# Two chunks of keys in one values step of an audio tower's attention on eight cores

## The chip, the cores and the metric

The kernel runs on one Trainium2 chip, on eight NeuronCores that work side by side on a sample each and exchange nothing. The time is the device time of the slowest core in microseconds. Lower is better.

## The reference, cut to what matters

A sample is 128 channels by 750 time steps. An exponential smoothing in both directions and a projection make 750 tokens of 256 features. Then follow attention, a mixture of eight experts of which each token takes one, a second attention with rotated queries and keys, and a product of quantized values, each with a layer norm ahead and its input added. Both attentions are causal with 16 heads of 16 features:

```python
scores = jnp.einsum('bhqd,bhkd->bhqk', q, k) / math.sqrt(DH)
scores = jnp.where(causal, scores, -jnp.inf)
attn = jax.nn.softmax(scores, axis=-1)
out = jnp.einsum('bhqk,bhkd->bhqd', attn, v)
```

(This is the second; the first divides by the root of 256.)

## The kernel before, in words

The 750 tokens are six blocks of 125 (`TB`), and two blocks make a part of 250 (`TP`; `NP` = 3 parts `p`). The sixteen heads are four groups `g` of four. Queries, keys and values of a part come from projections (`qk`, `v`); queries and keys are split into three bf16 pieces each (`mid`, `low`), written to DRAM (`out`) and read back strip by strip into `qp` and `kp` (`strips`), both through SP's queue.

Attention has two passes. The search (`max`) multiplies queries with keys into three PSUM banks that rotate (`MBANKS`), and VectorE takes the maximum of each row (lines 1120 and 1123). When a round of heads is searched, its maxima are transposed (`shift`), copied out and sent by DMA into the last rows of `qp`. From then on `scores` (line 721) gives scores with the maximum already subtracted, transposed: the 125 keys of a block on the partitions, the queries of the heads in the columns. A chunk is one block of keys for the four heads of a group; it takes two steps of scores of 500 columns, or one where only half of the queries see the block. ScalarE exponentiates each step (line 909) from one of two PSUM banks (`SBANKS`) into `probs`, a ring of five chunks (`RING`). GpSimd zeroes what lies above the diagonal (line 1008). The step `values` (line 739) then adds a chunk's product with the values to `acc`: four matmuls in f32, which the profile counts as eight instructions, each head on 17 columns of the array of its own; the 17th gives the row sum. A group of heads has two, four or six chunks, by part. After the last, ScalarE copies `acc` out (`sums`), TensorE turns it back to tokens (`turn`) and VectorE divides by the row sums. There is a single `acc` bank, so the next group's first values wait for that copy.

What follows (`ao`, `wo`, norms, `logit`, `mask`, `w1`, `w2`, `qktok`) are the experts and the next layer's projections of a part; those of one part run beside the attention of the next.

The order of all of this is made ahead by a planner, `program()`: each step has a list of pairs of engine and estimated time (`WORK`) and a list of needs (`all_steps`). The planner walks through time; where several steps could begin on an engine at the earliest moment, the one with the longest way to the end goes first, with corrections by kind (`FIRST`). What comes out is a fixed list for each engine (`ORDER`), and each engine issues its instructions strictly in that order and waits on semaphores. So an instruction that waits holds back all behind it on its engine. A step of scores on ScalarE is kept back in the plan until the ring has a free place (`held`); on the chip that is the wait for `s_pv`, which counts the chunks whose values matmuls are done.

Of the kernel before, what the change touches and what calls it, by code (L numbers as in the profile page):

```python
# [21 lines left out]
ACT = mybir.ActivationFunctionType  # L22
# [7 lines left out]
NP = 3  # L30
# [4 lines left out]
NG = H // GH  # L35
# [39 lines left out]
KEYS = [[BP * p] + list(range(1)) * (p > 0) + [BP * p + 1] + list(range(1, BP * p)) for p in range(NP)]  # L75
# [4 lines left out]
ABANKS = 1  # L80
# [15 lines left out]
def queries_of(p, k):  # L96

    return TB if KEYS[p][k] == BP * p + 1 else TP


def diagonal(p, k):
    return KEYS[p][k] >= BP * p


def score_steps(layer, p, g, k):

    return [("scores", layer, p, g, k, half) for half in range(GH * queries_of(p, k) // 500)]
# [7 lines left out]
def max_work(layer, r, u):  # L115
# [13 lines left out]
    "mid": [("ACT", 0.55)], "low": [("DVE", 0.6)], "out": [("SP", 0.47)],  # L129
    "strips": [("SP", 0.47 * NSTRIP)],  # L130
    "v": [("PE", 0.95), ("ACT", 0.3)], "max": max_work, "shift": [("PE", 0.1), ("ACT", 0.2), ("SP", 0.47)],
    "scores": score_work, "values": lambda layer, p, g, k: [("PE", queries_of(p, k) / 600 + 0.08)], "sums": [("ACT", 0.3)],
    "turn": [("PE", 0.48), ("DVE", 0.6)], "ao": [("PE", 0.5), ("ACT", 0.5)], "wo": [("PE", 0.95), ("DVE", 0.35)],
    "logit": [("PE", 0.15), ("DVE", 1.2)], "mask": [("PE", 0.1), ("ACT", 0.3)], "w1": [("PE", 2.1), ("ACT", 1.2)],
    "w2": [("PE", 2.0), ("DVE", 0.35)], "qktok": [("PE", 1.85), ("DVE", 1.9)], "quant": [("DVE", 2.6)],
# [21 lines left out]
def all_steps():  # L157
# [3 lines left out]
    def add(s, *needs):  # L161
        steps[s] = needs
# [35 lines left out]
    def attention(layer):  # L198
        for r, (p, h0, nh) in enumerate(ROUNDS):
            for u in range(len(UNITS[r])):  # L200
                add(("max", layer, r, u), *[("strips", layer, w, p) for w in range(2)], ("prepare",))
            add(("shift", layer, r), ("max", layer, r, len(UNITS[r]) - 1))
        for p in range(NP):
            for g in range(NG):
                a = (layer * NP + p) * NG + g
                for k, kb in enumerate(KEYS[p]):
                    for s in score_steps(layer, p, g, k):
                        add(s, ("shift", layer, ROUND_OF[p, g]))
                    add(("values", layer, p, g, k), *score_steps(layer, p, g, k), ("v", layer, kb),
                        *[("sums",) + divmod((a - ABANKS) // NG, NP) + ((a - ABANKS) % NG,)] * (a >= ABANKS and k == 0))  # L210
                add(("sums", layer, p, g), ("values", layer, p, g, len(KEYS[p]) - 1),
                    *[("turn",) + divmod((a - 4) // NG, NP) + ((a - 4) % NG // 2,)] * (a >= 4))
            for pair in range(2):
                add(("turn", layer, p, pair), *[("sums", layer, p, 2 * pair + i) for i in range(2)])
# [29 lines left out]
def program():  # L244
# [11 lines left out]
    chunk_of, score_no = {}, {}  # L256
    for s in needs:
        if s[0] == "values":
            chunk_of[s[1:]] = len(chunk_of)
        if s[0] == "scores":  # L260
            score_no[s] = len(score_no)
    score_list, chunk_list = list(score_no), list(chunk_of)
# [22 lines left out]
    begun, ended = {s: [] for s in needs}, {}  # L285
# [35 lines left out]
    def held(s, i):  # L321
        if s[0] == "w1" and s[2] == 0 and len(begun["w1", s[1], 1]) < 1:
            return True
        if s[0] == "scores" and i == 1:
            n = chunk_of[s[1:5]] - RING
            return n >= 0 and ("values",) + chunk_list[n] not in ended
        return False

    while waiting:
# [8 lines left out]
        at, _, s, i, e = min((c for c in could if c[0] <= t0), key=lambda c: c[1])  # L338
# [14 lines left out]
STEPS = all_steps()  # L353
# [1 line left out]
PLACES = {s: (n % MBANKS, n // MBANKS) for n, s in enumerate(s for s in ORDER["PE"] if s[0] in SEARCH)}  # L355
PLACES |= {s: (MBANKS + n % DBANKS, n // DBANKS) for n, s in enumerate(s for s in ORDER["PE"] if s[0] in PRODUCTS)}
SCORES = {s: n for n, s in enumerate(s for s in STEPS if s[0] == "scores")}
CHUNKS = {s[1:]: n for n, s in enumerate(s for s in STEPS if s[0] == "values")}


def tower(nc, x, first, b_tok_in, wqvk_in, causal_in, misc_in, wo0_in, w1_in, w2_in, wqkv_in, wo1_in, rhs_in, out):
    ctx = ExitStack()
    with ctx:
# [248 lines left out]
        def _(pe):  # L612
# [109 lines left out]
                              qp[:, p, h, TP - nq:TP], start=True, stop=True, skip_group_check=True)  # L722
                last.then_inc(s_scores, 1)

            def values(s, layer, p, g, k):
                a = (layer * NP + p) * NG + g
                n = CHUNKS[s[1:]]
                nq, kb = queries_of(p, k), KEYS[p][k]
                if diagonal(p, k):
                    pe.wait_ge(s_masked, 2 * a + (kb - BP * p) + 1)  # L730
                else:
                    pe.wait_ge(s_exp, SCORES[score_steps(layer, p, g, k)[-1]] + 1)
                if k == 0:
                    if a == 0:
                        pe.wait_ge(s_zeroed, 1)

                    need(pe, s_osb, a - ABANKS + 1)
                for j in range(GH):
                    last = mm(acc[32 * j:32 * j + DH + 1, a % ABANKS, TP - nq:TP], va[layer][:, kb, g * GH + j, :],  # L739
                              probs[:, n % RING, j * nq:(j + 1) * nq], start=(k == 0), stop=False,  # L740
                              skip_group_check=True)
                last.then_inc(s_pv, 1)
# [106 lines left out]
        def _(act):  # L849
# [52 lines left out]
            def scores(s, layer, p, g, k, half):  # L902
                scale = (1.0 / 16.0, 0.25)[layer]
                n, chunk = SCORES[s], CHUNKS[layer, p, g, k]
                if half == 0:
# [6 lines left out]
            def sums(s, layer, p, g):  # L912
                a = (layer * NP + p) * NG + g
                act.wait_ge(s_pv, CHUNKS[layer, p, g, len(KEYS[p]) - 1] + 1)
                if a >= 4 and g % 2 == 0:
# [415 lines left out]
```

## Time and profile before

| | us |
|---|---|
| runs, median (lowest to highest of 3) | 352.52 (350.73 to 353.45) |
| span of the profiled execution, slowest core | 349.1 |
| spans of its eight cores | 340.7 to 349.1 |
| TensorE busy with matmuls | 263.7 |
| VectorE busy | 208.6 |
| ScalarE busy | 170.4 |

The span runs from the first to the last instruction of the profiled execution. That execution's own time isn't recorded beside it, so the median of the runs stands for it, 3.4 us above the span. Matmuls overlap in TensorE's pipeline, and an instruction's length is more than its share of a series: the distances between starts say more than the lengths.

### The profile page before, as it was taken

What the parts mean: (1) busy time and instruction counts of PE and PEld (TensorE: products, weight loads), DVE (VectorE), ACT (ScalarE), POOL (GpSimd) and SP (SyncE); (2) the same over time, 40 slices, a digit from 0 to 9 for tenths busy, and PEclk for the clock granted to TensorE, in tenths of its full rate; (3) what the DMA queues carried; (4) which work ended last, traced back from release to release, by engine and by line L of the source; (5) the groups of instructions that cost most, each with busy time, mean ns of one, the idle gap of its engine ahead of it and who ended that gap; (6) DMA issues with size and microseconds to landing.
All of it is one profiled execution on the core that took longest, in us unless ns stands there. A gap on an engine that the chain in (4) does not pass through costs nothing. (4 is left out here: it accounts for less than half of the span.)

```text
span 349.1 us, 5930 instructions; the slowest of 8 cores (340.7 to 349.1 us)
## 1 busy us (share of the span) xinstructions
PE 263.7 (76%) x2146; PEld 185.8 (53%) x2146; DVE 208.6 (60%) x640; ACT 170.4 (49%) x318; POOL 61.5 (18%) x132
## 2 busy tenths in 40 slices
PE   0406855737999999999988689499957999897721
PEld 0204745626666687674654668475635666463401
DVE  5444342735787795777166455458943989991041
ACT  9404440004585778663871252264652666674310
POOL 8014000202322321120021100122210130211010
PEclk9965996956999999999999689659996999996865
DMA  7950298986000000000068139300490000002000
GB/s 141 241 188 5 91 143 166 205 119 76 4 2 3 3 2 2 2 4 1 0 114 133 21 104 129 36 2 0 130 135 7 3 0 3 4 0 61 1 0 29
DMA packets 15208, 20.13 MB, mean 58 GB/s; under 512 B 2147, under 2 KB 12366, under 8 KB 15179
## 3 DMA queue, kind: packets, MB, share of 16 engines
q1 hardware_dynamic: 15179, 19.75, 30.5%
q8 instruction: 17, 0.28, 0.4%
q14 instruction: 12, 0.10, 0.1%
HBM read 14.23 MB, written 5.38 MB: 56 GB/s over the span
## 5 line engine op out<-in xcount | busy, mean ns | idle before, releaser
L909 ACT ACTIVATE probs<-st 125x500 f32<-125x500 f32 x168 | 91.9, 586 | 53.0 <-PE st L721 50.5
L1120 DVE CUSTOM_DVE_ANT_0 aside<-bank,causal 125x500 bf16<-125x500 f32 (+1 forms) x128 | 75.1, 608 | 24.3 <-PE bank L693 23.2
L693 PE MATMUL bank<-kp,qp 96*125 96x250 bf16 (+1 forms) x384 | 71.9, 286 | 22.7 <-DMA kp<-spread 22.3
L721 PE MATMUL st<-qp,kp 99*125 99x250 bf16 (+1 forms) x384 | 66.6, 282 | 11.7 <-DMA qp<-mt 8.6
L693 PEld LDWEIGHTS bank<-kp,qp 96*125 96x125 bf16 x384 | 50.3, 155 | 37.7 <-DMA kp<-spread 23.9
L1123 DVE TENSOR_REDUCE mx<-bank 125x1 f32<-125x250 f32 (+2 forms) x88 | 41.6, 483 | 30.8 <-PE bank L697 17.8
L1008 POOL TENSOR_SCALAR_AFFINE_SELECT probs<-probs 125x500 f32<-125x500 f32 x48 | 30.9, 646 | 153.9 <-ACT probs L909 153.6
L721 PEld LDWEIGHTS st<-qp,kp 99*125 99x125 bf16 x384 | 42.1, 147 | 28.6 <-ACT probs L909 11.0
L739 PE MATMUL acc<-probs,va 125*17 125x250 f32 (+1 forms) x768 | 53.4, 371 | 2.1 <-ACT probs L909 1.3
L865 ACT ACTIVATE xn<-res,offset,rstd 125x256 f32<-125x256 f32 x24 | 13.0, 592 | 25.7 <-POOL offset L999 25.5
L739 PEld LDWEIGHTS acc<-probs,va 125*17 125x17 f32 x768 | 15.2, 98 | 19.0 <-issue 10.2
L637 PE MATMUL bank<-w_first,hidden 128*125 128x256 f32 x12 | 5.8, 655 | 22.1 <-DVE hidden L1037 12.5
L858 ACT ACTIVATE os<-acc 128x250 f32<-128x250 f32 x24 | 9.1, 380 | 20.4 <-PE acc L739 20.4
L1093 DVE TENSOR_TENSOR rest<-bank,parts 128x500 f32<-128x500 f32 x12 | 8.0, 675 | 18.4 <-ACT parts L858 17.6
L858 ACT ACTIVATE va<-bank 125x256 f32<-125x256 f32 x12 | 4.6, 384 | 28.2 <-PE bank L628 28.2
L858 ACT ACTIVATE xt<-bank 128x500 f32<-128x500 f32 (+1 forms) x21 | 12.4, 588 | 9.0 <-PE bank L620 5.3
L637 PEld LDWEIGHTS bank<-w_first,hidden 128*125 128x125 f32 x12 | 3.7, 325 | 23.5 <-issue 12.5
L994 POOL TENSOR_SCALAR veps<-mv 125x2 f32<-125x2 f32 x15 | 3.4, 223 | 71.6 <-DVE mv L1080 71.3
L1085 DVE TENSOR_TENSOR res<-bank,res 125x256 f32<-125x256 f32 x18 | 7.6, 422 | 12.6 <-PE bank L628 7.2
L628 PE MATMUL bank<-w_o,xt 128*125 128x256 f32 x48 | 14.1, 426 | 1.3 <-ACT xt L858 0.7
L653 PE MATMUL bank<-xt,w_qvk 128*128 128x250 f32 x48 | 12.7, 425 | 1.9 <-DVE rest L1093 1.9
L858 ACT ACTIVATE parts<-bank 128x500 bf16<-128x500 f32 x12 | 7.0, 584 | 13.2 <-PE bank L661 8.0
(128 smaller groups left out, 366.0 us busy)
## 6 DMA issues: line engine op xcount, KB each, us to landing
spread<-parts SPq DMA_DIRECT2D x12, 375.0 KB, 3.6
qp<-spread SPq DMA_DIRECT2D x36, 125.0 KB, 4.5
kp<-spread SPq DMA_DIRECT2D x36, 125.0 KB, 6.7
w<-in_w SPq DMA_DIRECT2D x2, 512.0 KB, 14.8
w_qvk<-in_wqvk SPq DMA_DIRECT2D x1, 768.0 KB, 13.5
w_qkv<-in_wqkv SPq DMA_DIRECT2D x1, 768.0 KB, 16.5
out<-res SPq DMA_DIRECT2D x3, 250.0 KB
w_o<-in_wo SPq DMA_DIRECT2D x2, 256.0 KB, 15.8
```

Source lines behind the costliest of these rows:

```text
L628: last = mm(o[0:TB, 0:D], xt[:, c, t * TB:(t + 1) * TB], weights[:, c], start=(c == 0), stop=(c == KC - 1))
L637: last = mm(o[0:TB, j * D:(j + 1) * D], fwd[:, t * TB:(t + 1) * TB], w_tok, start=True, stop=True)
L653: last = mm(o[:, c * TP:(c + 1) * TP], w_qvk[:, k, col:col + 128], xt[:, k, tokens(p)], start=(k == 0), stop=(k == KC - 1))
L693: last = mm(o[0:TB, j * n + k:j * n + k + w], qp[0:KROWS, p, h0 + j, i % BP * TB:(i % BP + 1) * TB], kp[layer][0:KROWS, (k0 + k) // TP, h0 ...
L721: last = mm(st[n % SBANKS][0:TB, j * nq:(j + 1) * nq], kp[layer][:, kb // BP, h, kb % BP * TB:(kb % BP + 1) * TB], qp[:, p, h, TP - nq:TP] ...
L739: last = mm(acc[32 * j:32 * j + DH + 1, a % ABANKS, TP - nq:TP], va[layer][:, kb, g * GH + j, :], probs[:, n % RING, j * nq:(j + 1) * nq], ...
L858: return nc.scalar.activation(o, i, ACT.Copy)
L865: last = nc.scalar.activation(dst[:, t, :], src[:, t, :], ACT.Identity, bias=offset[:, t:t + 1], scale=rstd[:, t:t + 1])
L909: nc.scalar.activation(probs[:, chunk % RING, half * 500:(half + 1) * 500], st[n % SBANKS][0:TB, 0:500], ACT.Exp, scale=scale).then_inc(s_ ...
L1008: g.affine_select(out=o, in_=o, compare_op=ALU.is_ge, fill=0.0, base=0, pattern=[[0, GH], [1, TB]], channel_multiplier=-1).then_inc(s_mask ...
L1120: ins = v.tensor_tensor_reduce(masked[:, (layer * NUNITS + FIRST_UNIT[r] + u) % ASIDE, 0:n], o[0:TB, 0:n], causal[:, T - n:T], 1.0, NEG, A ...
L1123: ins = v.tensor_reduce(to, o[0:TB, 0:nh * n].rearrange("p (h t) -> p h t", h=nh), AX.X, ALU.max)
```

## The change

A step of `values` takes two chunks that follow each other in the group's order. It first waits for the probabilities of both, then issues the four matmuls of the first and the four of the second. The matmuls, the ring, the counting of chunks in `s_pv` and the number of instructions stay as they were. In the planner's list a group has one, two or three values steps in place of two, four or six; each needs the scores of both chunks and the values of both blocks. Its estimated time on TensorE is the two chunks' columns divided by 600 plus 0.27 (before: a chunk's columns divided by 600 plus 0.08, for each), and a chunk's place in the ring is free when the pair that held it is done.

```diff
--- before.py
+++ after.py
@@ -129,7 +129,7 @@
     "mid": [("ACT", 0.55)], "low": [("DVE", 0.6)], "out": [("SP", 0.47)],
     "strips": [("SP", 0.47 * NSTRIP)],
     "v": [("PE", 0.95), ("ACT", 0.3)], "max": max_work, "shift": [("PE", 0.1), ("ACT", 0.2), ("SP", 0.47)],
-    "scores": score_work, "values": lambda layer, p, g, k: [("PE", queries_of(p, k) / 600 + 0.08)], "sums": [("ACT", 0.3)],
+    "scores": score_work, "values": lambda layer, p, g, j: [("PE", sum(queries_of(p, 2 * j + i) for i in range(2)) / 600 + 0.27)], "sums": [("ACT", 0.3)],
     "turn": [("PE", 0.48), ("DVE", 0.6)], "ao": [("PE", 0.5), ("ACT", 0.5)], "wo": [("PE", 0.95), ("DVE", 0.35)],
     "logit": [("PE", 0.15), ("DVE", 1.2)], "mask": [("PE", 0.1), ("ACT", 0.3)], "w1": [("PE", 2.1), ("ACT", 1.2)],
     "w2": [("PE", 2.0), ("DVE", 0.35)], "qktok": [("PE", 1.85), ("DVE", 1.9)], "quant": [("DVE", 2.6)],
@@ -203,12 +203,13 @@
         for p in range(NP):
             for g in range(NG):
                 a = (layer * NP + p) * NG + g
-                for k, kb in enumerate(KEYS[p]):
-                    for s in score_steps(layer, p, g, k):
+                for j in range(len(KEYS[p]) // 2):
+                    both = [s for k in (2 * j, 2 * j + 1) for s in score_steps(layer, p, g, k)]
+                    for s in both:
                         add(s, ("shift", layer, ROUND_OF[p, g]))
-                    add(("values", layer, p, g, k), *score_steps(layer, p, g, k), ("v", layer, kb),
-                        *[("sums",) + divmod((a - ABANKS) // NG, NP) + ((a - ABANKS) % NG,)] * (a >= ABANKS and k == 0))
-                add(("sums", layer, p, g), ("values", layer, p, g, len(KEYS[p]) - 1),
+                    add(("values", layer, p, g, j), *both, *[("v", layer, KEYS[p][k]) for k in (2 * j, 2 * j + 1)],
+                        *[("sums",) + divmod((a - ABANKS) // NG, NP) + ((a - ABANKS) % NG,)] * (a >= ABANKS and j == 0))
+                add(("sums", layer, p, g), ("values", layer, p, g, len(KEYS[p]) // 2 - 1),
                     *[("turn",) + divmod((a - 4) // NG, NP) + ((a - 4) % NG // 2,)] * (a >= 4))
             for pair in range(2):
                 add(("turn", layer, p, pair), *[("sums", layer, p, 2 * pair + i) for i in range(2)])
@@ -256,7 +257,8 @@
     chunk_of, score_no = {}, {}
     for s in needs:
         if s[0] == "values":
-            chunk_of[s[1:]] = len(chunk_of)
+            for i in range(2):
+                chunk_of[(*s[1:4], 2 * s[4] + i)] = len(chunk_of)
         if s[0] == "scores":
             score_no[s] = len(score_no)
     score_list, chunk_list = list(score_no), list(chunk_of)
@@ -323,7 +325,7 @@
             return True
         if s[0] == "scores" and i == 1:
             n = chunk_of[s[1:5]] - RING
-            return n >= 0 and ("values",) + chunk_list[n] not in ended
+            return n >= 0 and ("values", *chunk_list[n][:3], chunk_list[n][3] // 2) not in ended
         return False
 
     while waiting:
@@ -355,7 +357,7 @@
 PLACES = {s: (n % MBANKS, n // MBANKS) for n, s in enumerate(s for s in ORDER["PE"] if s[0] in SEARCH)}
 PLACES |= {s: (MBANKS + n % DBANKS, n // DBANKS) for n, s in enumerate(s for s in ORDER["PE"] if s[0] in PRODUCTS)}
 SCORES = {s: n for n, s in enumerate(s for s in STEPS if s[0] == "scores")}
-CHUNKS = {s[1:]: n for n, s in enumerate(s for s in STEPS if s[0] == "values")}
+CHUNKS = {(*s[1:4], 2 * s[4] + i): 2 * n + i for n, s in enumerate(s for s in STEPS if s[0] == "values") for i in range(2)}
 
 
 def tower(nc, x, first, b_tok_in, wqvk_in, causal_in, misc_in, wo0_in, w1_in, w2_in, wqkv_in, wo1_in, rhs_in, out):
@@ -722,14 +724,25 @@
                               qp[:, p, h, TP - nq:TP], start=True, stop=True, skip_group_check=True)
                 last.then_inc(s_scores, 1)
 
-            def values(s, layer, p, g, k):
+            def values(s, layer, p, g, pair):
+
+                for k in (2 * pair, 2 * pair + 1):
+                    await_probs(layer, p, g, k)
+                for k in (2 * pair, 2 * pair + 1):
+                    sum_values(layer, p, g, k)
+
+            def await_probs(layer, p, g, k):
                 a = (layer * NP + p) * NG + g
-                n = CHUNKS[s[1:]]
-                nq, kb = queries_of(p, k), KEYS[p][k]
+                kb = KEYS[p][k]
                 if diagonal(p, k):
                     pe.wait_ge(s_masked, 2 * a + (kb - BP * p) + 1)
                 else:
                     pe.wait_ge(s_exp, SCORES[score_steps(layer, p, g, k)[-1]] + 1)
+
+            def sum_values(layer, p, g, k):
+                a = (layer * NP + p) * NG + g
+                n = CHUNKS[layer, p, g, k]
+                nq, kb = queries_of(p, k), KEYS[p][k]
                 if k == 0:
                     if a == 0:
                         pe.wait_ge(s_zeroed, 1)
```

## Rows read from the trace of the kernel before

**Rows 1.** The page: head, busy time by engine, one group of instructions
```profile
span 349.1 us, 5930 instructions; the slowest of 8 cores (340.7 to 349.1 us)
...
PE 263.7 (76%) x2146; PEld 185.8 (53%) x2146; DVE 208.6 (60%) x640; ACT 170.4 (49%) x318; POOL 61.5 (18%) x132
...
L1120 DVE CUSTOM_DVE_ANT_0 aside<-bank,causal 125x500 bf16<-125x500 f32 (+1 forms) x128 | 75.1, 608 | 24.3 <-PE bank L693 23.2
```

**Rows 2.** Busy time by stage, slowest core; columns in the first line
```profile
core 7: us, PE busy (x) PEld busy (x) DVE busy (x) ACT busy (x) POOL busy (x), PEclk, DMA share, GB/s
84.00:178.00 94.00, 91.50 (x863) 63.54 (x865) 66.68 (x239) 64.81 (x129) 20.95 (x44) 1.00 0.02 6
222.00:264.00 42.00, 34.35 (x276) 24.91 (x277) 28.61 (x90) 22.85 (x46) 9.37 (x16) 0.83 0.34 57
264.00:314.00 50.00, 47.90 (x484) 30.97 (x482) 43.56 (x152) 30.49 (x63) 9.06 (x18) 0.95 0.01 2
314.00:327.00 13.00, 10.33 (x88) 4.43 (x81) 1.55 (x4) 7.20 (x15) 1.27 (x2) 0.74 0.14 42
```

**Rows 3.** TensorE's timeline: start, length, line, tiles, shapes, [idle before it]
```profile
241.82 0.59 PE L661 MATMUL bank<-w_first,qr 125*128 125x125 f32 x4
...
263.65 0.78 PE L693 MATMUL bank<-kp,qp 96*125 96x250 bf16 x3 [5.18 <-DMA kp<-spread]
264.37 3.12 PE L739 MATMUL acc<-probs,va 125*17 125x250 f32 x32
```

**Rows 4.** TensorE's timeline: first and last values runs of 73, a projection
```profile
84.65 0.62 PE L739 MATMUL acc<-probs,va 125*17 125x250 f32 x8
...
177.00 0.65 PE L661 MATMUL bank<-w_first,qr 125*128 125x125 f32 x4
...
325.01 0.62 PE L739 MATMUL acc<-probs,va 125*17 125x250 f32 x8
325.82 0.62 PE L739 MATMUL acc<-probs,va 125*17 125x250 f32 x8 [0.19 <-ACT probs L909]
```

**Rows 5.** TensorE's timeline, 98.9 to 106.2
```profile
98.92 0.38 PE L721 MATMUL st<-qp,kp 99*125 99x250 bf16 x2
99.23 0.62 PE L739 MATMUL acc<-probs,va 125*17 125x250 f32 x8
99.77 0.43 PE L721 MATMUL st<-qp,kp 99*125 99x250 bf16 x2
100.04 0.38 PE L693 MATMUL bank<-kp,qp 96*125 96x250 bf16 x2
100.26 0.38 PE L721 MATMUL st<-qp,kp 99*125 99x250 bf16 x2
100.48 0.48 PE L693 MATMUL bank<-kp,qp 96*125 96x250 bf16 x3
100.89 0.41 PE L739 MATMUL acc<-probs,va 125*17 125x125 f32 x8
101.23 0.43 PE L721 MATMUL st<-qp,kp 99*125 99x250 bf16 x2
...
104.55 1.67 PE L739 MATMUL acc<-probs,va 125*17 125x250 f32 x32
106.15 1.13 PE L628 MATMUL bank<-w_o,xt 128*125 128x256 f32 x4
```

**Rows 6.** VectorE's waits, 264 to 314: total us, times, longest
```profile
DVE mx L1123 <- PE bank L693: 10.0, 3, 6.4
```

**Rows 7.** ScalarE's timeline, around 129.5 and 257
```profile
129.53 1.07 ACT L909 ACTIVATE probs<-st 125x500 f32<-125x500 f32 x2 [0.69 <-PE acc L739]
...
257.23 1.05 ACT L909 ACTIVATE probs<-st 125x500 f32<-125x500 f32 x2
```

**Rows 8.** VectorE's timeline, 177.8 to 180.8
```profile
177.82 0.65 DVE L1209 TENSOR_REDUCE r_abs<-rhs_t 128x2 f32<-128x512 f32 x1
...
180.76 0.67 DVE L1093 TENSOR_TENSOR rest<-bank,parts 128x500 f32<-128x500 f32 x1
```

## Prediction

> **What bounds the kernel now.** I read the page's totals first, then busy time by stage, then TensorE's instructions in order of time, then the waits of VectorE and the places where ScalarE and VectorE are late.
>
> The span of the slowest core is 349.1 us and TensorE is the busiest engine in it, 76% [rows 1]. The median of the runs is 352.52, so 3.4 us lie around the span; I take them as fixed, and add every saving to 352.5. The share of 76% is a mean over very different stages [rows 2]. From 84 to 178 (attention of layer 0, with the experts of its first tokens between) TensorE is busy 91.5 of 94.0 us at granted clock 1.00, VectorE 66.7, ScalarE 64.8: TensorE sets the length. From 222 to 264 it is busy 34.4 of 42.0, and the stage ends in a wait of 5.18 us for the keys' transfers [rows 3]. From 264 to 314 TensorE is busy 47.9 and VectorE 43.6 of 50.0: two engines near their limit. The tail from 314 to 327 is a chain of scores, exponentials and values at a mean clock of 0.74. What follows, 327 to the end, holds no values steps.
>
> The values matmuls stand in TensorE's order as runs between other work. Reading its timeline from the first at 84.65 to the last, which begins at 325.01 [rows 4], I count 73 runs for 96 chunks: 58 of one chunk, 11 of two, 4 of four. By stretch: 35 runs with 45 chunks before 177; 2 with 3 chunks up to 182; 10 with 12 from 225 to 258; 22 with 30 from 264 to 315; 4 with 6 in the tail.
>
> **What a run costs beside its chunks.** From the start of a one-chunk run of 250 queries to the start of what follows is 0.54 us (99.23 to 99.77); one chunk of 125 queries takes 0.34 (100.89 to 101.23); a run of four, three of 250 and one of 125, takes 1.60 (104.55 to 106.15) [rows 5]. With a cost f per run and c per 250 queries, c + f = 0.54 and c/2 + f = 0.34 give c = 0.40, f = 0.14; the run of four then comes to 1.54, and with c = 0.42, f = 0.13 to 1.60. I take f = 0.13. Entering costs too: two score matmuls ahead of a search take 0.22 (100.26 to 100.48), ahead of values 0.31 (98.92 to 99.23), so 0.09 more. Leaving costs again where scores follow: 0.27 (99.77 to 100.04) in place of 0.22, so 0.05. A run that disappears gives back 0.22 to 0.27 us of TensorE's time at full clock; I take 0.24.
>
> **The change part by part.** The instructions are the same: 768 values matmuls with their weight loads, the same exponentials, masks and copies. Each two chunks now make one step, so there are at most 48 runs, at least 25 fewer. The order of all engines is made anew by the greedy planner; I cost the grouping first and the order as a rival.
>
> Layer 0, before 177: 45 chunks make 22 or 23 pairs, so 35 runs become 22: 13 x 0.24 = 3.1 us. Nothing covers it: TensorE idles 2.5 of 94 us here, and the experts of the first tokens, up to the keys that layer 1 waits for (the transposes at 177.00 [rows 4]), are queued among these steps. I take all of it (bounds 13 x 0.22 = 2.9 and 13 x 0.27 = 3.5; below that if the order changes). From 177 to 182, 2 runs stay 2.
>
> Layer 1, 225 to 258: 10 runs become 6, worth 4 x 0.24 = 1.0 us; but all that is ready ahead of the wait of 5.18 us ends in that wait. The last transposes that feed those transfers begin at 241.82 [rows 3], and only two of the runs lie before them, which become one: 0.2 us.
>
> Layer 1, 264 to 314: 22 runs become 15: 7 x 0.24 = 1.7 us. VectorE has 43.6 of 50 us of work here and its only large wait, 10.0 us in three with one of 6.4, is for search results [rows 6], most of it behind the late transfers at the start. So it can follow TensorE only in part. I take half, 0.8 us (bounds 0 and 1.7).
>
> Tail: 4 runs become 3, 0.24 to 0.48 us for the lower clock; I take 0.3. Against it, the last chunk's matmuls start at 325.82 after 0.19 us of waiting for probabilities, and the chunk before ran from 325.01 [rows 4]. As a pair both start at 325.82, and a chunk of 0.42 us moves onto the chain. The tail loses 0.1.
>
> The added wait. TensorE is served in order; a pair waits for both chunks' probabilities, and whatever is queued behind it waits too. I compared, for all 96 chunks, the end of the exponential or mask with the start of the matmuls: the second chunk of a pair was ready before its present place every time, by 0.05 us at the least. So if the first sinks to the second's place, no new wait arises on TensorE. The first chunk's place in the ring of five is freed later, though, and ScalarE is in order as well: an exponential that waits for the ring holds back score banks, transposed copies and sums. Among the odd-numbered chunks, whose ring place now comes free only with a whole pair, only three exponentials start before that would be so; the largest, at 129.53 after a wait of 0.69 us [rows 7], would start 0.84 later, the others 0.24 and 0.05. I take 0.2, since TensorE has other work (bounds 0 and 1.1).
>
> Sum: -3.1 - 0.2 - 0.8 + 0.1 + 0.2 = -3.8, so **352.5 - 3.8 = 348.7 us**. All 25 runs at 0.27, with neither loss, would give 345.8; the layer-0 part at half and nothing in layer 1 gives 351.3. The forecast's own range is 345.8 to 351.3.
>
> **The rivals.**
> 1. TensorE isn't the limit that its busy time suggests, and saved time becomes waiting. Then 352.5. For it: busy time contains pipelined overlap, and VectorE, 43.6 of 50 us in the search of layer 1, has little room [rows 2]. Against it: the starts in layer 0 follow each other as the shapes alone would set them [rows 5]. The Trainium skill, in Perfetto Trace Analysis, section Identifying the Most-Contended Engine, has a rule that speaks for this rival: matmul busy time is no good measure of headroom, the share of weight loads is, set beside the occupancy of the other engines. By that rule VectorE, 60% against 53% of weight loads, is the most contended, and the change leaves 352.5; the trace doesn't bear the rule out in layer 0, where VectorE idles 27 us of 94 [rows 2]. Chance 0.2.
> 2. The new order, not the grouping, decides. Two places in this order lose time. The four chunks issued at 264.37 take 3.12 us [rows 3]; their last exponentials ended at 258.28 [rows 7], but they stand behind two search steps that wait for the keys. And VectorE begins the preparation of the last weights at 177.82, and takes up the remainder of the keys, transposed at 177.00, only at 180.76 [rows 8]. If the planner puts the chunks ahead of the search, they hide in the wait and 3.1 more is won: 345.6. It may also make another such place. Chance of the better order 0.17.
> 3. Slower: VectorE starves of search banks between 264 and 314. A search keeps three banks; at 608 ns a reduction [rows 1] full banks feed VectorE for 1.8 us. A pair of full chunks holds TensorE 0.84 + 0.24 = 1.1 us without a break, and with the four score steps that it needs, 0.88, some 2.0 if the planner lets them stand together; today one chunk and two score steps hold it 0.42 + 0.24 + 0.44 = 1.1. If banks are then only partly full, each of 15 pairs costs VectorE up to 0.5: 7.5 us lost where 0.8 was to be won, so 348.7 + 0.8 + 7.5 = 357.0. It eats the rest of the gain, 3.0 us, at 0.2 us a pair and passes 1% at 0.43. For it: VectorE's load there. Against it: the order sets searches between the scores, so a stretch without a search is seldom that long. Chance 0.13.
> That the matmuls don't come together can't be, since one step issues both.
>
> **How the numbers follow.** The forecast has 0.45, the rivals 0.2, 0.17 and 0.13, and 0.05 is left for another order that loses. A measurement of this kernel can tell about 1%, 3.5 us, from no change, so faster means under 349.0. The forecast lies close to that line: 0.29 of its 0.45 falls below, 0.16 within. With rival 2 (0.17) and 0.02 of the rest, faster has 0.48; with rival 1 (0.2) and 0.02, the same has 0.38; slower is 0.14. The range for 8 in 10 runs from 344.0, below rival 2, to 354.5, and leaves out most of rival 3.
>
> **What would show it.** Right: at most 48 runs, one-pair runs of two full chunks taking about 0.97 us and mixed ones about 0.76; the granted clock from 84 on still 1.00; the projections of layer 1 that stand at 177 some 3 us earlier; the last shift of a search some 4 us earlier. Wrong: TensorE waiting for probabilities inside 84 to 178, ScalarE waiting for values matmuls, VectorE waiting for search banks after 264, or longer waits for the keys ahead of layer 1's searches, which would mean that the order moved the critical projections.

## The result and the profile after

The changed kernel takes 359.22 us (median of 4 runs, 356.25 to 360.59), beside 351.62 for the kernel before on the same chip: a ratio of 1.0207, 95% interval 1.0158 to 1.0257. It is slower, by 1.6 to 2.6%; the forecast was 348.7 us, and the range ended at 354.5. Some executions are slow, whatever the kernel, and all ratios leave those out; the profiles of e8_last_alone and e14_after_split below fell into such executions, so no time is read from them.

The page of the changed kernel, lines that answer to [rows 1]: span, busy time, VectorE's dearest group, and the values matmuls.

```profile
span 358.9 us, 5957 instructions; the slowest of 8 cores (343.5 to 358.9 us)
...
PE 263.6 (73%) x2146; PEld 190.0 (53%) x2146; DVE 207.8 (58%) x640; ACT 170.3 (47%) x318; POOL 61.9 (17%) x132
...
L1133 DVE CUSTOM_DVE_ANT_0 aside<-bank,causal 125x500 bf16<-125x500 f32 (+1 forms) x128 | 75.1, 608 | 25.3 <-PE bank L695 24.7
...
L752 PE MATMUL acc<-probs,va 125*17 125x250 f32 (+1 forms) x768 | 48.4, 374 | 5.4 <-ACT probs L922 4.9
```

The same group of values matmuls in the kernel before:

```profile
L739 PE MATMUL acc<-probs,va 125*17 125x250 f32 (+1 forms) x768 | 53.4, 371 | 2.1 <-ACT probs L909 1.3
```

The numbers of matmuls, weight loads, and instructions of VectorE and ScalarE are as before. The values matmuls are busy 5.0 us less (48.4 for 53.4), and TensorE waits ahead of them for 5.4 us in place of 2.1. The stages, columns as in [rows 2]:

```profile
core 6: us, PE busy (x) PEld busy (x) DVE busy (x) ACT busy (x) POOL busy (x), PEclk, DMA share, GB/s
84.00:178.00 94.00, 91.87 (x858) 67.47 (x862) 69.28 (x250) 64.64 (x129) 22.71 (x47) 0.97 0.04 6
222.00:264.00 42.00, 35.60 (x281) 25.20 (x279) 28.55 (x91) 21.45 (x43) 9.67 (x16) 0.90 0.33 54
264.00:314.00 50.00, 41.07 (x409) 27.66 (x409) 38.45 (x132) 26.23 (x54) 7.82 (x16) 0.93 0.05 10
314.00:327.00 13.00, 10.65 (x91) 6.11 (x91) 5.87 (x22) 7.68 (x16) 1.68 (x3) 0.87 0.08 21
```

Layer 0 is as full as it was (its clock is 0.97, since the first scores come at 83.99, behind a wait of 6.31 us, where the lower level was still granted). From 264 to 314 TensorE has fallen from 47.9 to 41.1 us of 50; 2.6 us of that are the wait for the keys, which ends at 266.64 here and ended at 263.65 before. Its timeline (start, length, line, shapes, [idle before]), answering to [rows 3 to 5]:

```profile
101.51 1.04 PE L752 MATMUL acc<-probs,va 125*17 125x250 f32 x16
102.48 0.43 PE L723 MATMUL st<-qp,kp 99*125 99x250 bf16 x2
...
103.95 0.83 PE L752 MATMUL acc<-probs,va 125*17 125x125 f32 x16
104.71 0.43 PE L723 MATMUL st<-qp,kp 99*125 99x250 bf16 x2
...
266.64 0.78 PE L695 MATMUL bank<-kp,qp 96*125 96x250 bf16 x3 [6.32 <-DMA kp<-spread]
...
299.28 1.04 PE L752 MATMUL acc<-probs,va 125*17 125x250 f32 x16 [1.09 <-ACT probs L922]
...
333.04 1.87 PE L752 MATMUL acc<-probs,va 125*17 125x250 f32 x16 [1.09 <-ACT probs L922]
```

A pair of full chunks takes 0.97 us and a mixed pair 0.76, as worked out; there are 47 runs of values in place of 73. New are the waits of 1.09 us ahead of a pair.

**Where the time went.** The start of a step differs from core to core, so the milestones below are means over the eight cores of one profiled execution each (us from the span's start; each the start of the named TensorE step). The first two columns are before and after; the others belong to experiments below.

| step on TensorE | before | after | e9 | e13 | e10 |
|---|---|---|---|---|---|
| last shift of layer 0 | 160.5 | 166.2 | 164.8 | 169.9 | 161.0 |
| transposes of the first keys of layer 1 | 176.9 | 170.4 | 172.9 | 177.4 | 177.4 |
| first search of layer 1 | 194.8 | 194.4 | 192.1 | 196.5 | 195.4 |
| search of the last part begins | 261.5 | 259.6 | 255.8 | 260.7 | 262.0 |
| last shift of layer 1 | 310.7 | 314.0 | 306.5 | 310.8 | 316.1 |
| end, mean core | 346.5 | 350.0 | 343.7 | 348.7 | 351.5 |
| end, slowest core | 349.1 | 358.9 | 347.6 | 355.8 | 359.0 |

The changed kernel is 6.5 us ahead at the key transposes that layer 1 waits for, but only 0.4 at the first search behind them, and 1.9 when the search of the last part begins. It then takes 54.4 us to the last shift (314.0 - 259.6) where 49.2 were needed, and loses 5.2. TensorE's busy time in that stretch is nearly the same (47.5 us in the mean, before 47.1); its idle time is 6.9 for 2.1. The tail is the same. So beside the kernel before, the loss of the mean core lies in one stretch, as waiting. By rounds of that search, on the slowest core, before and then after:

```profile
263.65:277.26 13.61, 13.61 (x125) 9.14 (x126) 9.37 (x34) 6.11 (x12) 1.59 (x3) 0.82 0.01 1
277.26:288.89 11.63, 11.09 (x119) 7.03 (x118) 10.28 (x37) 7.83 (x18) 3.57 (x8) 1.00 0.01 2
288.89:301.82 12.93, 12.32 (x123) 8.14 (x124) 12.17 (x44) 8.28 (x18) 2.62 (x6) 1.00 0.01 2
301.82:313.15 11.33, 10.38 (x112) 6.60 (x107) 10.89 (x40) 7.55 (x15) 1.27 (x2) 1.00 0.01 2
sum 49.50, PE 47.40 PEld 30.91 DVE 42.72 ACT 29.77 POOL 9.06; mean PE 11.85 PEld 7.73 DVE 10.68 ACT 7.44 POOL 2.27
```

```profile
266.64:284.20 17.56, 16.79 (x157) 10.73 (x158) 13.27 (x45) 10.07 (x20) 3.77 (x8) 0.86 0.01 2
284.20:296.00 11.80, 9.85 (x97) 7.36 (x93) 9.90 (x35) 5.50 (x12) 1.41 (x3) 1.00 0.08 22
296.00:310.25 14.25, 11.90 (x139) 7.61 (x140) 11.90 (x43) 9.82 (x20) 2.63 (x6) 1.00 0.01 2
310.25:322.09 11.84, 9.93 (x86) 6.39 (x82) 9.23 (x33) 5.33 (x11) 1.28 (x2) 0.86 0.08 24
```

Each line ends with a shift. The four of after add up to 55.45 us, with 48.47 of TensorE and 44.31 of VectorE: TensorE idles 7.0 us in place of 2.1, VectorE 11.1 in place of 6.8. The first round takes 3.95 us more, 3.2 of them TensorE's busy time, since 157 matmuls stand in it in place of 125. The three others have 322 in place of 354, and still take 37.9 us in place of 35.9, for TensorE now idles in them (6.2 us, before 2.1). Its waits in the stretch after the keys are there, and VectorE's (columns as in [rows 6]):

```profile
PE acc L752 <- ACT probs L922: 2.6, 3, 1.1
PE st L723 <- ACT probs L922: 1.4, 4, 0.5
PE st L723 <- DMA qp<-mt: 1.0, 1, 1.0
```

```profile
DVE mx L1136 <- PE bank L695: 10.6, 4, 7.2
DVE aside L1133 <- PE bank L695: 2.8, 2, 1.9
```

Before, the first kind and the last had:

```profile
PE acc L739 <- ACT probs L909: 0.7, 1, 0.7
DVE aside L1120 <- PE bank L693: 0.4, 2, 0.2
```

### The profile page after: what moved, and what is told of

Read it like the earlier page. It is cut to its first block and busy times, and to the rows that moved or that the text cites. A ratio compares the mean times of both kernels' runs of the same rounds, so it can differ in the third digit from the quotient of the medians.

```text
span 358.9 us, 5957 instructions; the slowest of 8 cores (343.5 to 358.9 us)
## 1 busy us (share of the span) xinstructions
PE 263.6 (73%) x2146; PEld 190.0 (53%) x2146; DVE 207.8 (58%) x640; ACT 170.3 (47%) x318; POOL 61.9 (17%) x132
## 5 line engine op out<-in xcount | busy, mean ns | idle before, releaser
L695 PE MATMUL bank<-kp,qp 96*125 96x250 bf16 (+1 forms) x384 | 70.8, 285 | 28.7 <-DMA kp<-spread 26.8
L1133 DVE CUSTOM_DVE_ANT_0 aside<-bank,causal 125x500 bf16<-125x500 f32 (+1 forms) x128 | 75.1, 608 | 25.3 <-PE bank L695 24.7
L723 PE MATMUL st<-qp,kp 99*125 99x250 bf16 (+1 forms) x384 | 63.1, 274 | 12.5 <-DMA qp<-mt 7.3
L695 PEld LDWEIGHTS bank<-kp,qp 96*125 96x125 bf16 x384 | 49.3, 152 | 41.5 <-DMA kp<-spread 28.0
L723 PEld LDWEIGHTS st<-qp,kp 99*125 99x125 bf16 x384 | 39.7, 141 | 30.0 <-ACT probs L922 13.8
L752 PE MATMUL acc<-probs,va 125*17 125x250 f32 (+1 forms) x768 | 48.4, 374 | 5.4 <-ACT probs L922 4.9
L752 PEld LDWEIGHTS acc<-probs,va 125*17 125x17 f32 x768 | 18.5, 100 | 21.9 <-issue 10.0
L630 PE MATMUL bank<-w_o,xt 128*125 128x256 f32 x48 | 15.2, 455 | 1.7 <-DVE xn L1209 1.0
L810 PE MATMUL bank<-w,hidden 128*125 128x256 f32 x48 | 14.4, 451 | 0.1
```

Source lines behind the costliest of these rows:

```text
L630: last = mm(o[0:TB, 0:D], xt[:, c, t * TB:(t + 1) * TB], weights[:, c], start=(c == 0), stop=(c == KC - 1))
L695: last = mm(o[0:TB, j * n + k:j * n + k + w], qp[0:KROWS, p, h0 + j, i % BP * TB:(i % BP + 1) * TB], kp[layer][0:KROWS, (k0 + k) // TP, h0 ...
L723: last = mm(st[n % SBANKS][0:TB, j * nq:(j + 1) * nq], kp[layer][:, kb // BP, h, kb % BP * TB:(kb % BP + 1) * TB], qp[:, p, h, TP - nq:TP] ...
L810: mm(o[0:TB, 0:D], ghid[p % 2][:, m, j * TB:(j + 1) * TB], w_2[:, m, :], start=(m == 0), stop=False)
L1133: ins = v.tensor_tensor_reduce(masked[:, (layer * NUNITS + FIRST_UNIT[r] + u) % ASIDE, 0:n], o[0:TB, 0:n], causal[:, T - n:T], 1.0, NEG, A ...
```

## The experiments

All ratios are to the kernel before, measured beside each experiment, with the 95% interval. Us from a ratio take 352 us as the whole.

**Joining in the old order.** First the grouping alone. The order of before stays, and the first chunk of each pair moves to the second's place on TensorE.

```diff
+ORDER["PE"] = [s for s in ORDER["PE"] if s[0] != "values" or s[4] % 2 == 1]
...
+                for c in (k - 1, k):
+                    await_probs(layer, p, g, c)
+                for c in (k - 1, k):
+                    sum_values(layer, p, g, c)
```

> The order of the kernel before on every engine, and only this changed in it: the first chunk of each pair is taken out of its place on TensorE and issued together with the second, behind the waits for both. Theory O (the grouping gains as reckoned, and the loss comes from the new order that the planner makes with the larger step): faster than before by some 1.1%, ratio 0.985 to 0.995. Theory W (a step that waits for two chunks' probabilities holds TensorE back by more than its 25 saved runs give, in any order): ratio 1.00 or above, and TensorE's waits for probabilities rise by 3 us or more over those of before.

Measured: 1.0128 (1.0077 to 1.0179). The runs of values fell to 44, and still it lost. One pair shows what can happen. Before:

```profile
279.25 0.65 PE L721 MATMUL st<-qp,kp 99*125 99x250 bf16 x4
279.82 0.41 PE L739 MATMUL acc<-probs,va 125*17 125x125 f32 x8
280.16 0.59 PE L693 MATMUL bank<-kp,qp 96*125 96x250 bf16 x4
280.89 0.62 PE L739 MATMUL acc<-probs,va 125*17 125x250 f32 x8
281.44 0.32 PE L693 MATMUL bank<-kp,qp 96*125 96x250 bf16 x1
```

The same steps joined in e1_sunk:

```profile
282.90 0.65 PE L722 MATMUL st<-qp,kp 99*125 99x250 bf16 x4
283.38 0.54 PE L694 MATMUL bank<-kp,qp 96*125 96x250 bf16 x4
284.63 0.83 PE L751 MATMUL acc<-probs,va 125*17 125x125 f32 x16 [0.71 <-ACT probs L921]
285.39 0.38 PE L694 MATMUL bank<-kp,qp 96*125 96x250 bf16 x2
```

Before, the second chunk's exponential ended at 280.84, 0.05 us ahead of its matmuls. With the first chunk gone from ahead of the search step, TensorE reaches the pair sooner than that, and waits 0.71 us. From the scores to the start of what follows the values 2.49 us pass, where 2.19 did. Two more kernels split this case, with the same edit for a chosen set of pairs: e5_late_pairs joins the 25 whose second chunk had less than 0.70 us to spare (or whose chunks stood together already), e7_early_pairs the 23 others.

> The order of the kernel before; only the 25 pairs are joined at the second chunk's place that e7 leaves alone: those whose second chunk had its probabilities less than 0.70 us before its turn, and those that already stood together. Theory S (a joined pair reaches its turn 0.42 + 0.22 us sooner than the second chunk did, so it waits wherever the second chunk had less than 0.64 us to spare; summed over the kernel before that is 5.0 us): all of e1's loss is here, ratio 1.008 to 1.018. Theory P (TensorE isn't the limit anywhere, so joining is worth nothing and what is lost is the filling of waits, all over): about half of e1's loss, ratio 1.000 to 1.007.

> The order of the kernel before; only 23 pairs are joined at the second chunk's place, those that stood apart and whose second chunk had its probabilities at least 0.70 us before its turn. Everything else is as before. Theory S: no wait is added and 23 runs go, some 16 of them in layer 0, so most of the forecast gain appears, ratio 0.985 to 0.994. Theory P: the time that TensorE saves becomes waiting for maxima, exponentials and transfers, ratio 0.997 to 1.005.

Measured: 1.0078 (1.0031 to 1.0125) and 1.0066 (1.0022 to 1.0110). The first lies between the ranges of the two theories, and its interval covers parts of both. The second speaks against the theory of the lost slack: pairs with time to spare gained nothing either. In the profile of e7_early_pairs, from the first scores to the key transposes, TensorE is busy 1.4 us less than before in the mean and idle 1.4 us more (3.9 for 2.5). e15_first_sunk, later, joined only layer 0 in the old order:

> The order of before, with the 24 pairs of layer 0 joined at the second chunk's place and layer 1 as it was. If joining layer 0 pays with any order, 0.99, as in e9_pairs_first. If the saved time of an order that was made for single chunks turns into waits, as in e1_sunk, 1.00 to 1.01.

Measured: 1.0034 (0.9985 to 1.0083), and the last shift of layer 0 at 161.0 us in the mean, beside 160.5. From the first scores to the key transposes TensorE is busy 93.2 us for 95.1, and idle 4.2 for 2.5. In an order made for single chunks, joining gives nothing back, even where TensorE is full: what it saves turns into waiting.

**Is TensorE the limit in layer 0?** e6_short_values keeps order and runs of before and shortens matmuls; it leaves half of the queries of layer 0's wide chunks, a group's first apart, out of the sums.

```diff
-                    last = mm(acc[32 * j:32 * j + DH + 1, a % ABANKS, TP - nq:TP], ...
+                    short = TB if layer == 0 and k > 0 else nq
+                    last = mm(acc[32 * j:32 * j + DH + 1, a % ABANKS, TP - short:TP], ...
```

> The kernel before, but in layer 0 every chunk of 250 queries other than a group's first is summed for 125 of them only (those sums are left out of the output). 24 chunks by 0.21 us, 5.0 us of TensorE's time in the attention of layer 0 gone, with no change of order or waits. If TensorE sets the length there, as the prediction had it: the transposes of layer 1's keys, at 177 in the kernel before, come 4 to 5 us earlier against the first scores, ratio 0.985 to 0.990. If the search on VectorE and the exponentials set it as much (theory P): 0 to 2 us earlier, ratio 0.995 to 1.003.

Measured: 0.9883 (0.9817 to 0.9949). Of 5.0 us of TensorE's time about 4.1 came back (0.0117 x 352; by the interval 1.8 to 6.4), and in the profiles the mean core ends 3.7 us sooner. The other sign came in part only: the key transposes come 2.5 us earlier against the first scores, where 4 to 5 were expected. TensorE is the main limit there, when no wait is made in exchange.

**The pair's two waits.** e2_own_wait takes the changed kernel and lets each chunk wait for its own probabilities only (await_probs and sum_values in one loop).

> The changed kernel with its order, but inside a values step each chunk waits for its own probabilities only, so the first chunk's matmuls can run while the second's are awaited. Theory W: most of the loss goes, ratio to the kernel before at or below 1.008, and the waits of TensorE for probabilities ahead of values in the search of layer 1 fall from 2.6 us to about 1. Theory O: little changes, ratio 1.015 to 1.021.

Measured: 1.0146 (1.0057 to 1.0234). The ratio alone doesn't decide, since its interval overlaps that of the changed kernel and reaches below 1.008. The profiles do: TensorE's waits ahead of values in the last search fall from 2.6 to 0.8 us in the mean, those ahead of scores rise from 1.3 to 1.8, and the stretch still takes 53.5 us. The double wait is at most a small part of what costs.

**The planner's price.** These change a number in the planner's list, the time beside the columns, here called the price. e3_singles_cost and e11_singles_011 are the kernel before, with a chunk's 0.08 raised; nothing that the chip executes changes but the order. e4_pairs_016 and e12_pairs_022 are the changed kernel with a pair's 0.27 lowered.

```diff
-"values": lambda layer, p, g, k: [("PE", queries_of(p, k) / 600 + 0.08)]
+"values": lambda layer, p, g, k: [("PE", queries_of(p, k) / 600 + 0.135)]
```

> The kernel before with one chunk a step, and only the planner's estimate of a values step raised from 0.08 to 0.135 beside the columns, which is half of the 0.27 of the pair. So two steps are planned to take as long as a pair is in the changed kernel, and the order is made anew. If the estimate alone makes the worse order: ratio 1.010 to 1.025, as the changed kernel. If the size of the step makes it, or theory W holds: 0.995 to 1.005.

> The changed kernel with the planner's estimate of a pair lowered from 0.27 to 0.16 beside the columns, the sum of two old steps. The step is as before, the order another one. Theory O: the time moves with the order, by 0.5% or more from the changed kernel's 1.021, in either direction. Theory W: it stays between 1.016 and 1.026.

> The kernel before with single chunks, and only their price in the planner raised from 0.08 to 0.11; nothing that a chip executes changes but the order. At 0.135 the order alone cost 2.1%. If the planner's result scatters from order to order, this ratio falls anywhere from 1.00 to 1.02. If a higher price of values steadily makes a worse order, it lies between, near 1.01.

> The changed kernel with 0.22 for a pair's price beside its columns, between 0.16 (ratio 1.003) and 0.27 (1.021). If a higher price steadily makes a worse order: near 1.012. If orders scatter: anywhere from 1.00 to 1.03. In either case, by the theory that pairs cost in the last search, that stretch takes 53 to 55 us.

| | price | ratio | last search, mean core, us |
|---|---|---|---|
| before | 0.08 a chunk | 1 | 49.2 |
| e11_singles_011 | 0.11 a chunk | 1.0080 (1.0036 to 1.0124) | 53.4 |
| e3_singles_cost | 0.135 a chunk | 1.0212 (1.0160 to 1.0265) | 49.5 |
| e4_pairs_016 | 0.16 a pair | 1.0033 (0.9990 to 1.0076) | 54.0 |
| e12_pairs_022 | 0.22 a pair | 1.0122 (1.0061 to 1.0183) | 55.8 |
| after | 0.27 a pair | 1.0207 (1.0158 to 1.0257) | 54.4 |

The order alone moves the time by 2%. The change made two edits at once: 0.16 a pair is what two single chunks were priced before, and 0.27 is twice 0.135. The table takes them apart. At the old price, pairs in place of single chunks make no difference clear of noise (1.0033; a gain in layer 0 and a loss in layer 1, as two runs below show). At the higher price they make none either (1.0207 beside 1.0212). Between the prices lie 1.7% for pairs and 2.1% for single chunks. In both forms a higher price went with a longer time, three points each; that is an observation about this planner, not explained here, and e8_last_alone below doesn't fit it.

The last search is long with every order made for pairs, and with one made for single chunks. So it isn't the whole account: e4_pairs_016 takes as long there as the changed kernel, but comes to it at 254.5 us in the mean, 7.0 before the kernel before and 5.1 before the changed one.

**Which layer?** e8_last_alone kept the planner's pairs but left the last two chunks of every group single, to see whether a group's end is the place.

> The changed kernel's planner and steps, but the last two chunks of every group are steps of their own, and each chunk is estimated at 0.08 beside its columns, as in e4. If the loss in the last search (49.2 us from the third round's first search to the last shift in the kernel before, 54.4 changed, 53.9 in e4) comes from the last pair of a group, behind whose wait nothing else is ready: 49 to 51 us there, and ratio 0.985 to 1.000. If it comes from the planner's order as a whole: 53 us or more there, and ratio 1.003 or above.

Measured: 1.0205 (1.0107 to 1.0303). It isn't, or not alone. A chunk has the same price here as in e4_pairs_016, which was at 1.0033: an order can lose as much with no change in a chunk's price. Then pairs in one layer only, through the planner, 0.08 a chunk everywhere; e9_pairs_first has them in layer 0, e10_pairs_second in layer 1.

```diff
+TOGETHER = [[[(k, k + 1) for k in range(0, len(ks), 2)] if layer in (0,) else [(k,) for k in range(len(ks))] for ks in KEYS]
+            for layer in range(2)]
...
-                for j in range(len(KEYS[p]) // 2):
+                for j, ks in enumerate(TOGETHER[layer][p]):
```

> Layer 0 in pairs and layer 1 in single chunks, both through the planner, a chunk priced at 0.08 everywhere (a pair at 0.16, as in e4_pairs_016). If the pairs cost about 4.5 us in the search stretch of layer 1, as the runs with the planner's pairs showed (53.5 to 55.4 us against 49.2 to 49.5 with single chunks), and the order of e4_pairs_016 reached that stretch some 7 us sooner because of its layer 0, this kernel keeps the second without the first: ratio 0.98 to 0.99 and a search stretch of 49 to 50 us. If the order of a whole run is what matters, and the grouping of a layer says nothing on its own, the ratio is anywhere between 0.99 and 1.02, with no tie between layer and loss.

> The mirror of e9_pairs_first: single chunks in layer 0 and pairs in layer 1, 0.08 a chunk. The planner leaves the order up to the end of layer 0 nearly as it was before. If pairs cost in the search stretch of layer 1: the stretch takes 53 to 55 us and the ratio is 1.01 to 1.015. If not: 1.00.

Measured: e9_pairs_first 0.9907 (0.9869 to 0.9945), faster than both kernels; e10_pairs_second 1.0212 (1.0157 to 1.0268). TensorE's order in e10 is that of the kernel before for the first 347 of its steps, up to behind the first shift of layer 1. In the table of milestones e10 follows the kernel before to within 0.6 us until the last search begins, and there needs 54.1 us in place of 49.2. e9 needs 50.7. Up to step 322, behind layer 0, e9 and e4_pairs_016 have the same order on TensorE; what follows, with pairs in e4, costs 1.3%.

**The joining or the order?** Two kernels keep the planner's order for pairs and take the joining away: the first chunk is issued up to four TensorE steps sooner, where its probabilities were there on all eight cores. e13_first_split does it to 20 pairs of e9_pairs_first, e14_after_split to 44 of the changed kernel.

```diff
+AHEAD = {(0, 0, 0, 0): 4, (0, 0, 2, 0): 4, (0, 1, 0, 0): 4,
...
+for pair, n in AHEAD.items():
+    i = ORDER["PE"].index(("values", *pair))
+    ORDER["PE"][i] = ("values", *pair, 1)
+    ORDER["PE"].insert(i - n, ("values", *pair, 0))
```

> The order of e9_pairs_first, but the first chunk of 20 of its 24 pairs is issued two to four TensorE steps sooner, where the trace of e9_pairs_first had its probabilities ready on all eight cores; 20 runs of values more. If the joining is what gained in layer 0 (the theory of the saved time), about 20 x 0.24 = 4.8 us come back: ratio 1.00 to 1.005. If the order gained and the joining is worth nothing, the ratio stays at 0.99.

> The order of the changed kernel, with the first chunk of 44 of its 48 pairs issued up to four TensorE steps sooner, where its probabilities were ready on all eight cores. If the joined step holds TensorE's queue up and so costs, the ratio falls from 1.021 to 1.01 or less. If the order built around the pairs costs, it stays at 1.02, or rises by the 44 runs of values that are back: up to 1.04 if all of them counted.

Measured: 1.0053 (0.9999 to 1.0107) and 1.0440 (1.0361 to 1.0518). The first two runs below are pairs of e9_pairs_first; the four after them are the same chunks, apart, in e13_first_split:

```profile
99.90 1.04 PE L755 MATMUL acc<-probs,va 125*17 125x250 f32 x16
100.86 0.43 PE L726 MATMUL st<-qp,kp 99*125 99x250 bf16 x2
...
102.33 0.83 PE L755 MATMUL acc<-probs,va 125*17 125x125 f32 x16
103.09 0.43 PE L726 MATMUL st<-qp,kp 99*125 99x250 bf16 x2
```

```profile
102.94 0.62 PE L761 MATMUL acc<-probs,va 125*17 125x250 f32 x8
103.48 0.44 PE L731 MATMUL st<-qp,kp 99*125 99x125 bf16 x4
...
104.50 0.62 PE L761 MATMUL acc<-probs,va 125*17 125x250 f32 x8
105.05 0.43 PE L731 MATMUL st<-qp,kp 99*125 99x250 bf16 x2
...
105.62 0.41 PE L761 MATMUL acc<-probs,va 125*17 125x125 f32 x8
105.97 0.43 PE L731 MATMUL st<-qp,kp 99*125 99x250 bf16 x2
...
106.97 0.62 PE L761 MATMUL acc<-probs,va 125*17 125x250 f32 x8
107.52 0.43 PE L731 MATMUL st<-qp,kp 99*125 99x250 bf16 x2
```

By starts, 0.96 against 0.54 + 0.55, and 0.76 against 0.35 + 0.55: 0.13 and 0.14 us saved inside each pair, before what entering and leaving cost the neighbours. e13 has 78 runs of values where e9 has 60. Of these 18 more runs 16 stand ahead of the last shift of layer 0, which comes 5.1 us later; the first search of layer 1, behind all 18, comes 4.4 us later (0.24 each), the end 5.0. The ratios say the same: 0.0146 x 352 = 5.1 us. A moved chunk could also have cost by new waits, as in e1_sunk. It didn't: from the first scores to the key transposes TensorE is idle 3.9 us in e13 and 3.8 in e9, and busy 93.4 and 89.1. In the changed kernel the splits bring 38 runs back (85 for 47) and cost 0.0233 x 352 = 8.2 us, 0.22 each; that rests on two executions, and the two intervals leave some 3 us either way. So joining saves about what was forecast, once the order around it was made for pairs, and the loss of the changed kernel is in its order: with the joining taken out it stands at 4.4%. The split places were not planned anew, so that 4.4% is what this order costs as it stands, not what the best order for single chunks around it would.

**A price lower still, in layer 0 alone.** e16_first_012 is e9_pairs_first with 0.12 for a pair.

> e9_pairs_first with a pair of layer 0 priced at 0.12 beside its columns in place of 0.16; layer 1 as there. If a lower price makes a better order, as 0.27, 0.22 and 0.16 did for pairs in both layers, 0.985. If orders scatter, anywhere from 0.985 to 1.01.

Measured: 0.9930 (0.9890 to 0.9970), no different from e9_pairs_first. Its order on TensorE differs from that of e9 in 16 of 572 places, so this says little on the price.

## Why the prediction was wrong

**What bounds the kernel: right in the main for layer 0.** e6_short_values gave back 4.1 of 5.0 us and e13_first_split took 5.1. This speaks against rival 1, though in the old order saved time did become waiting. By the rule of the Trainium skill that stood beside it (Perfetto Trace Analysis, section Identifying the Most-Contended Engine) VectorE is the most contended, and e6_short_values, which lightens only TensorE's matmuls, would have stayed at 1.00; 0.9883 was measured.

**What a run costs: right within the noise.** 0.24 us were forecast; 0.28 and 0.22 come out of the ratios of the two splits, 0.97 and 0.76 for the two kinds of pair. The 3.4 us that the prediction put around the span are 1.7 in every execution where both are on record; as a constant of the sum that changes no saving.

**The first step that failed** is in the paragraph on the added wait: "So if the first sinks to the second's place, no new wait arises on TensorE." The second chunk's time to spare was read at the place where it stood. But when the first chunk leaves its earlier place, everything up to the second comes sooner by that chunk's own time, about 0.42 us and the run's 0.22. A second chunk with less than 0.64 us to spare can then wait. The chunk shown under e1_sunk had 0.05 us, the least that was cited, and there 0.71 us of waiting came of it. The saved time can only be kept if ready work fills the gap; in e15_first_sunk TensorE had 1.9 us less work up to the key transposes, and 1.7 us more idle time. e7_early_pairs, where every pair had time enough, shows that this isn't the whole: what it won went into idle time too, and no single wait could be shown to hold the loss. This step accounts for the old order with pairs, not for the measured time, since the changed kernel has an order of its own.

**The second step that failed, and the one that decided: "I cost the grouping first and the order as a rival."** The sum has no term for the new order, and none for the higher price that made it. In the old order the grouping is worth nothing or less; in the planner's it is worth about its 0.24 a run, but the order comes with it. The higher price alone, with single chunks, gave 1.0212; the grouping at the old price, in the order that comes of it, 1.0033. Rival 2 had the mechanism and the wrong sign: a chance of 0.17 for the better order, 0.05 for a worse one. Two of the prediction's signs of being wrong came: longer waits for the keys ahead of the first search of layer 1, and VectorE waiting for search banks.

**Layer 0, -3.1:** the step was about right in size, in the order of e9_pairs_first: 4.0 us ahead at the key transposes, 2.7 at the first search of layer 1 and 5.7 when the last search begins. In the changed kernel all but 0.4 us was lost by that first search. Its 6.5 us at the key transposes are a place in the order: they stand right behind the queries' (170.0 and 170.4 us in the mean), where before 7.1 us lay between (169.8 and 176.9). So the transfers of both follow each other closely: those of the queries are issued at 180.6 (before 178.2), those of the keys at 183.4 (before 187.0), and the search starts 11.0 us after the latter, where it was 7.8. TensorE's wait for keys ahead of it grew from 3.8 to 5.7 us in the mean. **225 to 258, -0.2:** from that first search to the last one 1.5 us were won.

**264 to 314, -0.8:** +5.2 was measured in the last search. This term missed by most. Rival 3 named the stretch and the price (7.5) but not the cause: VectorE does wait longer for search banks (2.8 us ahead of L1133, 0.4 before), yet TensorE idles too, and taking the pairs apart in the changed order made it slower, not faster. What the trace shows is a first round with 32 more matmuls in it and later rounds in which TensorE waits for exponentials. Why the planner packs this stretch less tightly with pairs of layer 1 stays open; no run separates the needs of a pair from the planner's choice among them.

**Tail, +0.1:** 13.7 us before and 13.8 after in the mean, from the last shift to the last turn, with the wait of 1.09 us at 333.04 in the place named. The last shift, which was to come 4 us earlier, came 3.3 later. **The ring, +0.2:** the 0.69 us that an exponential waited for values matmuls [rows 7] have gone; after shows no such wait.

Last, the metric is the slowest of eight cores. The mean core lost 3.5 us in the profiled executions, the slowest 9.8. Over the 58 executions of the kernel before that the ratios of the experiments use, it has 345.3 us for the mean core and 350.5 for the slowest; the changed one has 349.7 and 357.1. So it lost 4.4 and 6.6 us: a third of the loss is spread between cores. In e3_singles_cost, where the mean core lost 2.9 and the slowest 7.2, it is more than half. No run here tells what makes the spread.

## What to carry to other kernels

Time to spare is read with the change applied: a step that is joined to a later one takes its own duration out of the cover of that later one, so the wait to compare is the slack less what was moved out from ahead of it. Where a planner makes the order, try the edit in the old order, the new order with the edit undone, and the planner's prices changed by themselves; such runs tell a gain of the edit from a loss of the order. An edit that also changes a price is two edits. Apply a grouping where one engine is full (layer 0 here, 0.9% faster) and leave it out where the orders made for it come out longer (layer 1 here, 2.1% slower alone).

## What the runs showed of the hardware

A joined step can cost nearly twice as much right behind a long wait. TensorE had idled 6.32 us for keys; from 266.64 to 271 its granted clock was 0.50, the lower of its two levels (1.2 and 2.4 GHz), and the pair issued at 269.17 held it for 1.80 us until 270.97. The pair at 101.51, of the same shape and at granted clock 1.00, took 0.97:

```profile
269.17 1.87 PE L752 MATMUL acc<-probs,va 125*17 125x250 f32 x16
270.97 0.83 PE L723 MATMUL st<-qp,kp 99*125 99x250 bf16 x4
```
